# Attention weights written to PSUM as well, and the transposed selections of a graph layer kept in one PSUM bank

## The edit

ScalarE now takes the exponential twice: first into 32 columns of PSUM bank 1 (`weight_of`), then, as before, into the last columns of the message in SBUF. VectorE's `weigh` reads the weights from PSUM and the values from SBUF; before, both came from SBUF. The first write no longer stands behind the wait for the sums of two quads before; the second does. The sums wait for the second write and for the weighed message. The bank comes from the transposed selections, which had two banks in turns and now have one: a transpose waits until ScalarE has copied the quad before it. TensorE makes the transposes of quad k+4 behind the spreading of k+2 and the sums of k-1 instead of ahead of them.

```diff
-                self.ex = sem("exp_ready")
+                self.ex = sem("exp_in_psum")
+                self.share = sem("exp_in_message")
-        ATT_BANK = ((0, 1), (2, 3), 4)
+        ATT_BANK = (0, (2, 3), 4)
+        weight_of = bank[:, 1, 0:QUAD * HEADS]
# ScalarE
                     act.wait_ge(Z.logit, k0 + k + 1)
+                    act.activation(weight_of, att[:, r % 2, 2, :], ACT.Exp).then_inc(Z.ex, 1)
                     if not (first and r < 2):
                         act.wait_ge(Z.sum, (k0 + k - 1) * QUAD)
                     act.activation(msg[:, r % 2, :, D:MW], att[:, r % 2, 2, :].rearrange("p (j h) -> p j h", j=QUAD),
-                                   ACT.Exp).then_inc(Z.ex, 1)
+                                   ACT.Exp).then_inc(Z.share, 1)
# TensorE
                 pe.wait_ge(Z.sel, k0 + k + 1)
-                if not (isinstance(k, int) and k < 2):
-                    pe.wait_ge(Z.selt_sb, k0 + k - 1)
+                if not (isinstance(k, int) and k < 1):
+                    pe.wait_ge(Z.selt_sb, k0 + k)
                 for j in range(QUAD):
-                    m = pe.transpose(bank[:, ATT_BANK[0][r % 2], j * P:(j + 1) * P], sel[:, r % SEL_SLOTS, j, :], ident[:, :])
+                    m = pe.transpose(bank[:, ATT_BANK[0], j * P:(j + 1) * P], sel[:, r % SEL_SLOTS, j, :], ident[:, :])
...
             def sums(k, r):
+                pe.wait_ge(Z.share, k0 + k + 1)
                 pe.wait_ge(Z.msg, k0 + k + 1)
...
-                    if not (last and r + 4 >= QUADS):
-                        transposes(k + 4, r + 4)
                     if not (last and r + 2 >= QUADS):
                         spread(k + 2, r + 2, ahead[r % GROUP * QUAD:])
                     if not (first and r == 0):
                         sums(k - 1, (r - 1) % QUADS)
+                    if not (last and r + 4 >= QUADS):
+                        transposes(k + 4, r + 4)
# VectorE
                 dve.tensor_tensor(msg[:, r % 2, :, 0:D].rearrange("p j (h c) -> p j h c", h=HEADS),
                                   kv[:, s:s + QUAD, D:2 * D].rearrange("p j (h c) -> p j h c", h=HEADS),
-                                  msg[:, r % 2, :, D:MW].unsqueeze(3).to_broadcast([P, QUAD, HEADS, HD]), ALU.mult).then_inc(Z.msg, 1)
+                                  weight_of.rearrange("p (j h) -> p j h", j=QUAD).unsqueeze(3).to_broadcast([P, QUAD, HEADS, HD]), ALU.mult
+                                  ).then_inc(Z.msg, 1)
```

More of the change, by code:

```diff
@@ L1860, in copy_t @@
                     act.wait_ge(Z.qe, k0 + k - SELT_SLOTS + 1)
-                act.activation(sel_t[:, r % SELT_SLOTS, :, :], bank[:, ATT_BANK[0][r % 2], :].rearrange("p (j e) -> p j e", j=QUAD),
+                act.activation(sel_t[:, r % SELT_SLOTS, :, :], bank[:, ATT_BANK[0], :].rearrange("p (j e) -> p j e", j=QUAD),
                                ACT.Copy).then_inc(Z.selt_sb, 1)
```

## The program it belongs to

```python
# twice (l = 0, 1), with x of (6250, 128), all float32; every node has a loop to itself as well
q, k, v = (xp @ W + b).reshape(n, 8, 16)          # for Wq, Wk, Wv
att = einsum('ehd,ehd->eh', q[dst], k[src]) / 4   # one logit per edge and head, clipped to +-50
ex = exp(att - segment_max(att)[dst])
alpha = ex / (segment_sum(ex, dst)[dst] + 1e-16)
aggr = segment_sum(v[src] * alpha[:, :, None], dst)
x = x + (aggr @ Wo + bo)
x = x + gelu(layernorm(x) @ W1 + b1) @ W2 + b2
```

## The kernel as it stood

| quantity | value |
|---|---|
| median of three runs | 2766.29 us |
| the profiled execution, its own time | 2762.78 us |
| its span in the profile | 2761.0 us |
| granted TensorE clock, mean | 0.923 of full speed |
| PE, PEld busy | 77%, 64% |
| DVE, ACT, POOL busy | 72%, 62%, 65% |
| chain of waits, by engine | POOL 53%, issue 19%, PE 15%, DVE 7%, DMA 3% |

### Its profile

How to read it: one execution, slowest core, us unless ns; L and a number is a source line. 1 busy time by engine, 2 the same in 40 slices (tenths; PEclk the granted TensorE clock), 3 DMA queues, 4 the chain that set the end, 5 groups by cost and what they waited for, 6 DMA issues and landing times.

```text
span 2761.0 us, 60618 instructions
## 1 busy us (share of the span) xinstructions
PE 2137.5 (77%) x13885; PEld 1763.7 (64%) x13886; DVE 1993.2 (72%) x7056; ACT 1709.8 (62%) x4482; POOL 1795.6 (65%) x1900
## 2 busy tenths in 40 slices
PE   6989977666787877888888776677788787777777
PEld 5988933255576666676676654566666666666666
DVE  7888868756777777777877765666676676666675
ACT  5766656455566666666676635456666666666663
POOL 1240056477777777777777736777777777777773
PEclk9999979789999999999999988999998999999998
DMA  6786623233334434444433423333333333333332
GB/s 184 233 248 184 205 67 114 89 104 103 111 112 117 118 114 116 119 114 117 119 113 116 120 60 101 106 109 108 113 111 110 108 111 111 108 110 110 107 111 67
DMA packets 183239, 331.21 MB, mean 120 GB/s; under 512 B 39636, under 2 KB 94887, under 8 KB 182964
## 3 DMA queue, kind: packets, MB, share of 16 engines
q0 software_dynamic: 82704, 223.04, 28.3%
q1 hardware_dynamic: 99524, 104.49, 12.5%
q10 hardware_dynamic: 736, 0.93, 0.1%
HBM read 295.96 MB, written 20.71 MB: 115 GB/s over the span
## 4 chain that ended last, share of the span: by engine, by line
POOL 53%; issue 19%; PE 15%; DVE 7%; DMA 3%; DVEq 1%; ACT 1%; POOLq 1%; ACTq 0%; SPq 0%
POOL arena L1829 52%; PE bank L892 8%; DMA arena<-kv_rows,idx_stage 2%; PE bank L897 1%; DVE bn L1303 1%; PE bank L1205 1%; PE bank L1917 1%; PE bank L1572 1%; DVE arena L1323 1%; DVEq L1945 1%; DVE norm_stat L1308 0%; DVE aggregate L1956 0%; DVE arena L1964 0%; PE bank L1578 0%; PE bank L1188 0%
## 5 line engine op out<-in xcount | busy, mean ns | idle before, releaser
L1829 POOL DMA_INDIRECT arena<-kv_rows,idx_stage x1664 | 1619.3, 973 | 567.8 <-issue 499.6
L1917 PE MATMUL bank<-arena 128*128 128x136 f32 x3328 | 599.8, 312 | 316.7 <-DVE aggregate L1956 316.0
L1917 PEld LDWEIGHTS bank<-arena 128*128 128x128 f32 x3328 | 472.5, 204 | 425.5 <-DVE aggregate L1956 308.7
L1956 DVE TENSOR_TENSOR aggregate<-bank,aggregate 128x136 f32 x1664 | 490.8, 295 | 202.2 <-issue 98.7
L1908 PE MATMUL bank<-queries,arena 128*128 x3328 | 487.9, 293 | 128.8 <-DVE arena L1984 126.9
L1908 PEld LDWEIGHTS bank<-queries,arena 128*128 128x128 f32 x3328 | 435.4, 204 | 165.9 <-issue 165.0
L1984 DVE TENSOR_TENSOR arena<-bank,arena 128x512 f32<-128x512 f32 x416 | 286.5, 689 | 344.5 <-DMA arena<-kv_rows,idx_stage 278.0
L1850 ACT ACTIVATE arena<-iota_n,at_negdst 128x128 f32<-128x128 f32 x1664 | 527.4, 394 | 3.2 <-DMA kv_rows<-arena 1.7
L1874 ACT ACTIVATE arena<-arena 128x32 f32<-128x32 f32 x416 | 93.5, 225 | 479.8 <-DVE arena L2014 313.1
L1893 PE MATMUL bank<-ident,arena 128*128 128x128 f32 x1664 | 273.4, 290 | 65.4 <-issue 35.9
L1964 DVE TENSOR_TENSOR arena<-arena 128x512 f32<-128x512 f32 x416 | 284.8, 685 | 49.8 <-ACT arena L1874 49.0
(11 more groups left out here) (279 smaller groups left out, 2662.2 us busy)
## 6 DMA issues: line engine op xcount, KB each, us to landing
arena<-in_edge_attr_dram SPq DMA_DIRECT2D x248, 256.0 KB, 3.4
arena<-kv_rows,idx_stage POOLq DMA_INDIRECT x1664
kv_rows<-arena SPq DMA_DIRECT2D x12, 512.0 KB, 3.8
kv_rows<-arena SPq DMA_DIRECT2D x24, 256.0 KB, 2.2
arena<-in_x_dram SPq DMA_DIRECT2D x12, 256.0 KB, 4.0
x_rows<-arena SPq DMA_DIRECT2D x12, 256.0 KB, 2.9
x_stream<-arena SPq DMA_DIRECT2D x12, 256.0 KB, 2.3
queries<-arena SPq DMA_DIRECT2D x12, 256.0 KB, 2.7
```

The source lines that it names most:

```text
L1829: pool.indirect_dma_start(kv[:, n, :], None, kv_dram[l], bass.IndirectOffsetOnAxis(idx_stage[:, half % 2, n:n + 1], 0)).then_inc(Z.kv_in[s ...
L1917: pe.matmul(sums_of(j), sel[:, r % SEL_SLOTS, j, :], msg[:, r % 2, j, :], start=True, stop=True).then_inc(Z.sum, 1)
L1956: dve.tensor_tensor(a, sums_of(j), a, ALU.add).then_inc(Z.added, 1)
```

## A guess before measuring

The prediction took GpSimd's gathers to set the pace and subtracted their excess, less what stays, from the time before: 2766 - (45 - 8) = 2729 us, with a range of 2717 to 2751 us.

## Timing with the edit

Change in run time: -0.7%.

| | before | after |
|---|---|---|
| median of eight runs each, side by side | 2766.23 us (2763.4 to 2770.87) | 2747.14 us (2744.68 to 2748.85) |
| ratio, 95% interval | | 0.993 [0.9919, 0.9941] |
| span of the profiled execution | 2761.0 us | 2743.4 us |
| granted TensorE clock, mean | 0.923 | 0.919 |
| PE, DVE, ACT, POOL busy | 77%, 72%, 62%, 65% | 78%, 73%, 64%, 64% |

What follows compares the result with a forecast made beforehand.

Steps and rivals of the forecast that it cites:

- What causes the gathers' excess: GpSimd's gathers: 45 us above the median of 946 ns come from the weighing with both operands in SBUF; PSUM weights end that.
- What stays of the excess: GpSimd's gathers: short all-SBUF operations of the clipping and the updates still cost an estimated 8 us of the 45.
- the later transposes lie off the path: TensorE: the transposes moved later add nothing to the path, as their results are wanted two rounds on.
- the gathers set the pace wherever the change acts: GpSimd: 1664 gathers keep it busy 1619.3 us, and the chain of waits goes through them for over half the span.
- The strongest way to the other side: TensorE and ScalarE tied closely, rounds with updates behind the ring: GpSimd waits 0.1 us in 416 quads, 2808 us; slower: 0.05.

## Afterwards

### Why the prediction was right in direction and twice too large

The forecast was a gain of 37 us (2729 us in place of 2766); measured were 19 us (2747.14 in place of 2766.23). The gain comes from moving one operand of the weighing, VectorE's product of the gathered values and their weights, from SBUF to PSUM: by itself that gave about 30 us. About 11 us of it were lost again because TensorE's transposes of the selection matrices moved behind the sums of the messages. The measured time lies inside the range of 2717 to 2751 us, but the text of the forecast gives no reason for that range's upper end, so that the loss fitted in is in part luck. Below, a quad is four steps of 128 edges, a round is what each engine does per quad, and layer 0 and layer 1 are the two attention layers with 208 quads each.

**What causes the gathers' excess: right.** The step was that the 45 us by which the gathers exceed their median of 946 ns come from the weighing while it reads both operands from SBUF, and that a PSUM operand ends that. With the weights read from PSUM (a stretch that doesn't hold the true ones) and nothing else changed the gathers went from 1619.3 to 1575.3 us, and the kernel from 2759.6 to 2729.4 us. The trace of before bears it out gather by gather: of the 1664 gathers 170 started at least 9 ns into a weighing that then ran on for over 0.14 us, and they hold 44.7 us of the excess; the other 1494 hold 0.5 us. The Trainium skill's page "SBUF — State Buffer" says in "Who interferes with whom" that a VectorE instruction with two SBUF inputs contends with a GpSimd instruction that reads SBUF. The traces agree: the weighing held the gather up by as much as 566 ns. In the kernel after, where one of its inputs lies in PSUM, the 160 gathers that started so have no excess left (-0.1 us together).

**What stays of the excess: wrong, on the safe side.** 8 us were set aside for the short all-SBUF operations. About 1 us stayed (a mean of 947 ns against a median of 946; 21 gathers lay more than 15 ns above the median, by 2.1 us together). Had this been the only error, the time would have been below the forecast.

**That the later transposes lie off the path, "whose results are wanted two rounds on": wrong, and the main reason why the gain is 19 us and not 30.** The transposes made in round k-1 are for quad k+3, whose queries are indeed spread later; but the first thing that ScalarE does in round k is to copy them, and everything else that it does in the round, the exponential for the weighing among it, stands behind that copy. Behind the sums they come late: the copy waited 157.1 us for them in the kernel after, and at most 3 us with the transposes ahead and two banks, and the weighing's wait for the exponential rose from 49.0 to 80.6 us. The price was measured by itself: with the PSUM operand, two banks and one exponential, changing only the place of the transposes, from ahead to behind the sums, took the ratio to before from 0.9891 to 0.9935, about 12 us, and the 96 rounds from quad 80 to 176 of layer 0 from 493.2 to 504.7 us. That is the 0.993 of the whole change, whose range is 0.9919 to 0.9941.

**That the gathers set the pace wherever the change acts: wrong for half of layer 0.** The page's share of the chain (POOL 53%) was taken for both layers alike. In layer 0 finished nodes also get their projections for layer 1, so its rounds do more. With half of the gathers left out a round of layer 1 took 4.22 us in place of 5.08, but quads 80 to 176 of layer 0 still took 492.57 us, as with all of them (492.58), 5.13 us a quad. Four undelayed gathers take less, 5.00 us (1.250 each, issue to issue). So taking the delay out won nothing in these 96 quads (493.2 us with the operand in PSUM alone). The gathers used the time to run ahead: when VectorE started on quad 176 they were 4.5 quads ahead of it, and 2.0 in the kernel before. Of the excess of the gathers of quads 80 to 208, 15.9 us in the trace, which had been counted as gain, the operand alone brought 7.9 us, all of it in quads 176 to 208 (215.2 to 206.7 us), where the lead was used; the rest became a longer wait between the layers, 57.4 us in place of 49.3. That this error and the one of the 8 us nearly cancel is luck. The limit of the rounds is also why slower rounds cost in full in this stretch and nothing in layer 1, which gained its 20.0 us whole (1051.1 to 1031.1), where the gathers' excess had been 19.6 us.

**The sum put right.** By parts of the trace: 8.7 us from the first 80 quads, 20.0 from layer 1, 2.6 from quads 176 to 208, less 10.8 in quads 80 to 176; the first gather came 3.0 us later in the profiled execution, which is from the stages ahead of it; the change doesn't touch these, and over the traces of all kernels that gather starts between 551.6 and 557.7 us. Together 17.6 us of span. Seen from GpSimd, the gathers became 44.1 us shorter and its waits among them 23.6 us longer, 19.6 of these between the layers, where it waits for the queries that close layer 0 (49.3 to 68.9 us).

**The strongest way to the other side** was that one bank and transposes behind the sums bind TensorE and ScalarE so tightly that rounds fall behind, at 0.1 us a quad, which gave 2808 us. The size was right, 5.24 us a quad in place of 5.13, and the place wasn't: it held for 96 quads of 416, and some 5 us more came in the 32 quads behind them; the others had slack for it.

What isn't settled: quads 176 to 208 take 212.6 us in the kernel after and 207.8 us with the PSUM operand, two banks and the transposes behind. 4.1 of these 4.8 us lie between the multiply of the last quad of layer 0 and the first of layer 1, which are 59.5 us apart in the kernel after and 55.4 with two banks. They are 59.5 us apart as well with one bank, the transposes behind, one exponential and both operands in SBUF, which speaks for the single bank and against the second exponential, but neither was changed by itself. And how much of the slower round comes through the exponential, and how much through the update's matmuls, which in TensorE's round now come right behind the transposes, wasn't taken apart.

### What to carry to other kernels

When a transfer's issue on GpSimd sets the pace, look at the spread of its durations: here the distance of the mean from the median was what another engine took from it, and the timeline named the instruction that lay across the long ones. Before that excess is counted as gain, ask for each stretch whether the other engines could go faster; a run with half of the transfers left out showed it here. And work moved to the back of an engine's round isn't free because its final use is far off: find the first instruction on any other engine that touches its result, and what stands behind that one.

### What the runs showed of the hardware

What a gather and a weighing with both operands in SBUF do to each other depends on which starts first. In the kernel before, 164 gathers started 9 to 529 ns after a weighing had and took longer than the median, by 26 to 566 ns. What they lost ended with the weighing: the gather was done 0.82 us after the weighing's end (median), whatever the overlap, where one that nothing holds up takes 0.95 us in all. Another 60 gathers started up to 115 ns before a weighing or up to 24 ns after its start, and they lost nothing (from 9 to 24 ns both occur); of these pairs it was the weighing that could be longer, 746 ns at most where its median is 682, and only when the two starts lay within some 30 ns. A weighing that started further into a gather took no longer (a mean of 683 to 685 ns in 258 cases), so a gather under way costs the weighing at most 64 ns and the weighing costs a gather up to 566. With one operand in PSUM the weighing's median was 678 ns and its maximum 690.

VectorE's two long operations with one SBUF input left the gathers alone: in the kernel before, 222 gathers had the reduction of the same 128x512 elements under way shortly after their start (0.12 to 0.14 us) and 113 had the multiply with the PSUM operand, and neither group has an excess (-0.04 and -0.08 us together). Shorter operations with two SBUF inputs hold a gather up in the same way, but seldom: of the 1440 gathers of the kernel before that had no weighing under way at that time 26 lay more than 15 ns above the median, by 1.4 us together. The largest, 218 ns, stood beside a 128x256 product of the update that ended 0.34 us after the gather's start; a 128x32 product of the clipping that ended at 0.19 us cost 66 ns. The other 1414 lie a little below the median, so that the sum of all 1440 is 0.6 us.
